# Self-attention output projection contracted over two packed tiles, and the context visits one step earlier

## The diff under test

The 16 used partitions of each head are copied by 16 transfers a batch (`pack`) from `attT` into `attP`, two full tiles of 128 partitions, and the output projection contracts over these two with `woT`, loaded and transposed like the other weights, in place of four tiles with the zero-padded `woP`. The projection `op` moves from step 34 to 35 and k2 and k3 from 35 to 34; in the first stage `op` gets a slot of its own, so there are 28 slots. The context visits go from steps 1, 4, 7, 10 to 0, 3, 6, 9, and the chunks of row maxima with them; some steps of the next batch's attention (S_AT) and of the feed-forward part move by one or two. In the first stage some fold work moves to slot 4, and the first load of feed-forward weights goes behind the spread of queries and keys. The semaphore counts that follow from this, and the evacuation of `woP`, change with it.

```diff
-PV_AT = {1: ((-1, 9), (-1, 10), (-1, 11), (-1, 12)), 4: ((0, 0), (0, 1), (0, 2)), 7: ((0, 3), (0, 4), (0, 5)), 10: ((0, 6), (0, 7), (0, 8))}
+PV_AT = {0: ((-1, 9), (-1, 10), (-1, 11), (-1, 12)), 3: ((0, 0), (0, 1), (0, 2)), 6: ((0, 3), (0, 4), (0, 5)), 9: ((0, 6), (0, 7), (0, 8))}
 SUM_AT = 2
...
-CHUNK_PLAN = {1: (0, 0, 2), 2: (1, 1, 1), 3: (1, 1, 1), 4: (1, 1, 2), 5: (1, 1, 1), 6: (1, 1, 1), 7: (1, 1, 2), 8: (1, 1, 1), 9: (1, 1, 1), 10: (1, 1, 2)}
+CHUNK_PLAN = {1: (1, 1, 1), 2: (1, 1, 1), 3: (1, 1, 2), 4: (1, 1, 1), 5: (1, 1, 1), 6: (1, 1, 2), 7: (1, 1, 1), 8: (1, 1, 1), 9: (1, 1, 2), 10: (1, 1, 0)}
 PIECES = {}
...
 HS_LINK = (7, 14)
-S_AT = (11, 13, 14, 16, 17, 19, 21, 22, 24, 26, 27, 29)
+S_AT = (11, 13, 15, 16, 18, 19, 21, 22, 24, 26, 28, 29)
 T_LAG = 3
...
-A_PE = plan(x1T=2, kq=3, v=5, **{f"t{n}": S_AT[n] + T_LAG for n in range(GROUPS)}, **{f"pv{g}": S_AT[3 * g + 2] + T_LAG + 1 for g in range(4)},
-            **{f"s{n}": S_AT[n] for n in range(GROUPS)}, k0=33, k1=33, op=34, k2=35, k3=35, x2T=37)
-D_PE = plan(out0=8, out1=9, x3T=38, gu0=40, gu1=41, gu2=43, gu3=44, hT0=46, dn0=47, hT1=48, dn1=50)
-A_ACT = plan(x1=1, x1T=2, kq=3, parts=5, v=5, **{f"e{n}": S_AT[n] + 1 for n in range(GROUPS)}, **{f"t{n}": S_AT[n] + T_LAG for n in range(GROUPS)},
-             **{f"pv{g}": S_AT[3 * g + 2] + T_LAG + 1 for g in range(4)}, k0=33, k1=33, k2=35, k3=35, x2=36, x2T=37)
-D_ACT = plan(x3=13, xq=35, x3T=38, g0=40, g1=41, g2=43, g3=44, hq0=45, hT0=46, hq1=47, hT1=48)
+A_PE = plan(x1T=2, kq=3, v=5, **{f"pv{g}": S_AT[3 * g + 2] + T_LAG + 1 for g in range(4)}, **{f"t{n}": S_AT[n] + T_LAG for n in range(GROUPS)},
+            **{f"s{n}": S_AT[n] for n in range(GROUPS)}, k0=33, k1=33, k2=34, k3=34, op=35, x2T=37)
+D_PE = plan(out0=7, out1=8, x3T=36, gu0=40, gu1=41, gu2=43, gu3=44, hT0=46, dn0=47, hT1=48, dn1=50)
+A_ACT = plan(x1=1, x1T=2, kq=3, parts=5, v=5, **{f"e{n}": S_AT[n] + 1 for n in range(GROUPS)}, **{f"pv{g}": S_AT[3 * g + 2] + T_LAG + 1 for g in range(4)},
+             **{f"t{n}": S_AT[n] + T_LAG for n in range(GROUPS)}, k0=33, k1=33, k2=34, k3=34, x2=36, x2T=37)
+D_ACT = plan(x3=13, xq=34, x3T=36, g0=40, g1=41, g2=43, g3=44, hq0=45, hT0=46, hq1=47, hT1=48)
 A_DVE_FIRST = plan(**{f"r{n}": S_AT[n] + 2 for n in range(GROUPS)})
-A_DVE = plan(lna=0, kq=4, **{f"m{n}": S_AT[n] for n in range(GROUPS)}, k0=33, k1=33, op=34, k2=35, k3=35)
-D_DVE = plan(out=9, lnf=14, u0=40, u1=41, hs0=42, u2=43, u3=44, hs1=45, dn0=47, dn1=50)
+A_DVE = plan(lna=0, kq=4, **{f"m{n}": S_AT[n] for n in range(GROUPS)}, k0=33, k1=33, k2=34, k3=34, op=35)
+D_DVE = plan(out=8, lnf=14, u0=40, u1=41, hs0=42, u2=43, u3=44, hs1=45, dn0=47, dn1=50)
 A_POOL = plan(lna=0, parts=6, **{f"n{n}": S_AT[n] + 2 for n in range(GROUPS)}, lnb=35)
...
 FIRST_DVE[17] += ["k1"]
-FIRST_DVE |= {18: ["k2"], 19: ["op", "k3"]}
+FIRST_DVE |= {18: ["k2"], 19: ["k3"], 20: ["op"]}
 FIRST_PE[16] += ["k0"]
...
 FIRST_ACT[17] += ["k1"]
-FIRST_PE |= {18: ["pv3", "k2"], 19: ["op", "k3"], 20: ["x2T"]}
-FIRST_ACT |= {18: ["pv3", "k2"], 19: ["x2", "k3"], 20: ["x2T"]}
-SLOTS = 27
+FIRST_PE |= {18: ["pv3", "k2"], 19: ["k3"], 20: ["op"], 21: ["x2T"]}
+FIRST_ACT |= {18: ["pv3", "k2"], 19: ["k3"], 20: ["x2"], 21: ["x2T"]}
+SLOTS = 28
 FOLD_SETS = 3
...
 FOLD_DVE = 6
-FIRST_QUERIES = 21
-FIRST_CHUNKS = {22 + n: range(7 * n, min(7 * n + 7, NPC)) for n in range(5)}
+FOLD_AT[4] = [(1, 1), (0, 3), (1, 0), (1, 2)]
+FOLD_AT[5] = []
+FOLD_AT[6] = []
+FIRST_QUERIES = 22
+FIRST_CHUNKS = {23 + n: range(7 * n, min(7 * n + 7, NPC)) for n in range(5)}
 FF_TOT_AT = {6: 0, 11: 1, 16: 2}
 FF_T_AT = {10: 0, 15: 1, 20: 2}
-FOLDS_FIRST = (4, 20)
+FOLDS_FIRST = (4, 19, 20, 21)
 FF_DVE_AT = {5: [(0, "sum")], 6: [(0, "scale")], 10: [(1, "sum")], 11: [(1, "scale")], 15: [(2, "sum")], 16: [(2, "scale")]}
...
         wvT = sb("wvT", [P, KT, DM])
-        woP = sb("woP", [P, 4, DM])
+        woT = sb("woT", [P, KT, DM])
         M = sb("M", [P, KT, NH * DC])
...
         small_w["wv"] = acc[0][:, 0:512].rearrange("p (t n) -> p t n", t=2)
-        small_wo = acc[1][:, :].rearrange("p (t h d) -> p t h d", t=2, h=NH)
+        small_w["wo"] = acc[0][:, 512:1024].rearrange("p (t n) -> p t n", t=2)
         ff_w = [probs[:, 4, :], probs[:, 5, :]]
...
                                 sp.dma_start(wide[HD * r:HD * (r + 1), :, :], parts[part]).then_inc(kq_spread, 16)
+            def pack(b, g):
+                if g == 0:
+                    sp.wait_ge(side_full[A_BANK["op"]], a_at(b - 1, "op"))
+                sp.wait_ge(side_out[A_BANK[f"pv{g}"]], a_at(b, f"pv{g}"))
+                for hl in range(4):
+                    row = 64 * (g % 2) + HD * hl
+                    sp.dma_start(attP[row:row + HD, g // 2, :], attT[HP * hl:HP * hl + HD, g, :]).then_inc(att_packed, 16)
...
             load_x(0, 0)
-            for name, w in (("wq", wq), ("wk", wk), ("wv", wv)):
+            for name, w in (("wq", wq), ("wk", wk), ("wv", wv), ("wo", wo)):
                 sp.dma_start(small_w[name], w.rearrange("(t p) n -> p t n", p=P)).then_inc(w_loaded, 16)
-            sp.wait_ge(cst, 9)
-            for t in range(2):
-                sp.dma_start(small_wo[:, t, :, 0:HD],
-                             wo[t * P:(t + 1) * P, :].rearrange("p (h d) -> p h d", h=NH)).then_inc(w_loaded, 16)
             fold_loads(0)
-            ff_loads(0)
             fold_loads(1)
             spread(0)
+            ff_loads(0)
+            fold_loads(2)
             for tab, src in ((cos_s, cos_t), (sin_s, sin_t)):
...
             load_kv(0)
-            fold_loads(2)
             for m in range(1, 3):
                 fold_loads(m + 2)
+                if m == 2:
+                    pack(0, 0)
                 ff_loads(m)
...
                 fold_loads(hp)
+                pack(0, hp - 4)
             sp.wait_ge(fold_mn, NH // 2)
...
                         spread(b + 1)
+                    if q == 1 and not last(b):
+                        pack(b + 1, 0)
+                        pack(b + 1, 1)
+                    if q == 2 and not last(b):
+                        pack(b + 1, 2)
+                        pack(b + 1, 3)
                     if q == 2 and b + 2 < NB:
...
             pool.memset(negp[:, :], -0.5).then_inc(cst, 1)
-            pool.memset(small_wo, 0.0).then_inc(cst, 1)
             pool.memset(causal[:, :], 0.0).then_inc(cst, 1)
             pool.memset(identb[:, :], 0.0).then_inc(cst, 1)
-            pool.wait_ge(cst, 6)
+            pool.wait_ge(cst, 5)
             pool.affine_select(out=ident[:, :], in_=ident[:, :], compare_op=ALU.not_equal, fill=1.0,
...
                         act.wait_ge(add_dve, at(add_dve, 0, gq * N_DVE + gt - N_POOL))
+                if t == 0 and has_next:
+                    q_highs(nb, nq)
                 m = tile_rows(t)
...
                     act.activation(probs[0:m, slot(b, q, t), s * QC:(s + 1) * QC], p_sc[0:m, s, :], ACT.Exp).then_inc(p_ready[s], 1)
-                if t == 0 and has_next:
-                    q_highs(nb, nq)
-                if t == 2 and not (first(b) and q == 0):
+                if t == 1 and not (first(b) and q == 0):
                     pv_evac(*((b, q - 1) if q else (b - 1, NQ - 1)))
...
                 ins.then_inc(wt_out, 1)
-            act.wait_ge(wt_full, 3)
-            evac(wvT[:, :, :], p_side[:, 0, :]).then_inc(wt_out, 1)
-            for n in range(2):
-                act.wait_ge(wt_full, 4 + n)
-                evac(woP[:, 2 * n:2 * n + 2, :], p_side[:, (3 + n) % 2, :]).then_inc(wt_out, 1)
+            for n, dst in ((2, wvT), (3, woT)):
+                act.wait_ge(wt_full, n + 1)
+                evac(dst[:, :, :], p_side[:, n % 2, :]).then_inc(wt_out, 1)
             def ff_transposed(m):
...
                 n = q * NK + t
+                if t == 0 and has_prev:
+                    add(pb_, pq, NK - 1)
                 for name in A_DVE_FIRST.get(n, ()) if not last(b) else ():
                     a_side(b + 1, 1 - bp, name)
-                if t == 0 and has_prev:
-                    add(pb_, pq, NK - 1)
                 if t == 0 and has_next:
...
                     o = a_bank("op")
-                    pe.wait_ge(side_out[A_BANK["pv3"]], a_at(b, "pv3"))
+                    pe.wait_ge(att_packed, at(att_packed, b, 256))
                     for tt in range(TT):
-                        for g in range(4):
-                            ins = pe.matmul(o[:, tt * DM:(tt + 1) * DM], attT[:, g, tt * P:(tt + 1) * P], woP[:, g, :],
-                                            start=g == 0, stop=g == 3)
+                        for kt in range(KT):
+                            ins = pe.matmul(o[:, tt * DM:(tt + 1) * DM], attP[:, kt, tt * P:(tt + 1) * P], woT[:, kt, :],
+                                            start=kt == 0, stop=kt == KT - 1)
                     ins.then_inc(side_full[A_BANK["op"]], 1)
...
-            pe.wait_ge(cst, 12)
-            pe.wait_ge(w_loaded, 80)
-            for n, name in enumerate(("wq", "wk", "wv")):
```

(21 more changed lines are left out.)

## What the kernel has to compute

```python
x = x + attn(layernorm(x), wq, wk, wv, wo)
x = x + xattn(layernorm(x), ctx_512, Wq, w_kc_q, w_kc_kv, W_qr, W_kr, Wo)
x = x + ffn(layernorm(x), w_gate, w_up, w_down)

def attn(x, wq, wk, wv, wo):              # x: (8, 256, 256)
    q, k, v = ((x @ w.T).reshape(B, S, 16, 16) for w in (wq, wk, wv))
    scores = einsum('bqhd,bkhd->bhqk', q, k) / sqrt(16)
    att = softmax(where(causal, scores, -inf))
    out = einsum('bhqk,bkhd->bqhd', att, v).reshape(B, S, 256)
    return out @ wo.T                     # the output projection
```

## Where the time went without the edit

| | |
|---|---|
| Time, median of 3 runs | 1605.97 us (1605.27 to 1609.3) |
| The profiled execution | 1608.38 us, span 1606.6 us |
| TensorE (PE), busy share of the span | 94% |
| GpSimd (POOL) | 68% |
| VectorE (DVE) | 60% |
| ScalarE (ACT) | 54% |
| DMA engines | 46.64 MB, mean 29 GB/s |
| Chain of waits that ended last | PE 79%, DVE 7%, issue 7%, ACT 4% |

### Profiler output for the unedited kernel

One profiled execution on the slowest core, in us unless ns is written; L12 is line 12 of the kernel. 1 busy time (PEld: TensorE's weight loads), 2 busy tenths in 40 slices (PEclk: granted clock), 3 DMA queues, 4 the chain that ended last, 5 costly groups with the idle time before them and its releaser, 6 DMA issues.

```text
span 1606.6 us, 23484 instructions
## 1 busy us (share of the span) xinstructions
PE 1508.5 (94%) x7664; PEld 923.9 (58%) x7678; DVE 961.9 (60%) x1883; ACT 873.3 (54%) x1932; POOL 1090.0 (68%) x1023
## 2 busy tenths in 40 slices
PE   5798999999999999999999999999999999999996
PEld 3454555666655656566655656566665656555543
DVE  3334566656667566756657566766657576765635
ACT  2452466555755466555755476555655476554552
POOL 1450787668856887668856887668866887666771
PEclk9798999999999999999999999999999999999997
DMA  7730401013010400004010400004000400000000
GB/s 142 141 96 8 62 8 24 8 18 43 8 24 14 60 8 24 8 19 48 8 25 14 60 8 25 7 11 57 8 24 14 60 8 8 8 14 7 8 7 14
DMA packets 77460, 46.64 MB, mean 29 GB/s; under 512 B 41372, under 2 KB 73116, under 8 KB 77340
## 3 DMA queue, kind: packets, MB, share of 16 engines
q1 hardware_dynamic: 77340, 45.14, 16.0%
HBM read 25.86 MB, written 2.22 MB: 17 GB/s over the span
## 4 chain that ended last, share of the span: by engine, by line
PE 79%; DVE 7%; issue 7%; ACT 4%; DMA 1%; POOL 1%; SPq 1%; DVEq 0%; ACTq 0%; POOLq 0%
PE p_pv L1622 23%; PE p_mx L1595 12%; PE p_sc L1612 10%; PE p_sc L1613 9%; DVE pmax L1213 3%; PE p_side L1536 3%; PE p_mx L1584 2%; PE p_side L1446 2%; PE p_side L1475 2%; PE p_mx L1631 2%; PE p_side L1504 2%; PE p_side L1437 1%; ACT ps L808 1%; ACT probs L940 1%; PE p_side L1455 1%
## 5 line engine op out<-in xcount | busy, mean ns | idle before, releaser
L1213 DVE TENSOR_REDUCE pmax<-p_mx 128x1 f32<-128x402 f32 x1024 | 544.2, 569 | 381.9 <-PE p_mx L1595 370.3
L680 POOL TENSOR_TENSOR acc<-acc,probs 128x512 f32<-128x512 f32 x512 | 639.3, 1279 | 74.0 <-ACT probs L940 72.5
L940 ACT ACTIVATE probs<-p_sc 128x512 f32<-128x512 f32 (+1 forms) x832 | 471.9, 596 | 355.5 <-PE p_sc L1613 350.7
L1622 PE MATMUL p_pv<-probs,kv 128*64 128x512 f32 (+1 forms) x1664 | 387.1, 602 | 0.0
L1612 PE MATMUL p_sc<-Q,K 128*128 128x512 f32 (+1 forms) x832 | 366.0, 440 | 7.7 <-ACT probs L940 6.1
L1595 PE MATMUL p_mx<-K,Q 128*128 128x402 f32 x1024 | 328.0, 366 | 14.6 <-DVE pmax L1213 12.3
L1613 PE MATMUL p_sc<-Q,K 128*128 128x512 f32 (+1 forms) x832 | 328.7, 395 | 0.0
L1595 PEld LDWEIGHTS p_mx<-K,Q 128*128 128x128 f32 x1024 | 182.2, 188 | 186.8 <-issue 108.8
L1622 PEld LDWEIGHTS p_pv<-probs,kv 128*64 128x64 f32 (+1 forms) x1664 | 108.4, 137 | 207.8 <-issue 181.8
L649 POOL TENSOR_TENSOR ps<-ps,s_inv 128x512 f32<-128x512 f32 x96 | 119.4, 1244 | 123.1 <-DVE s_inv L1122 122.5
L1612 PEld LDWEIGHTS p_sc<-Q,K 128*128 128x128 f32 (+1 forms) x832 | 153.6, 185 | 58.5 <-ACT probs L940 23.5
(11 more groups left out here) (288 smaller groups left out, 1624.5 us busy)
## 6 DMA issues: line engine op xcount, KB each, us to landing
lent<-attT SPq DMA_DIRECT2D x88, 128.0 KB, 5.3
sums<-r_dram SPq DMA_DIRECT2D x62, 128.0 KB, 2.9
lent<-k_rest SPq DMA_DIRECT2D x40, 128.0 KB, 6.7
kv_in<-in_ctx_dram SPq DMA_DIRECT2D x8, 384.0 KB
x_in<-in_x_dram SPq DMA_DIRECT2D x8, 256.0 KB, 3.4
out_dram<-xn SPq DMA_DIRECT2D x7, 256.0 KB, 2.2
probs<-in_L_xattn_Wq_dram SPq DMA_DIRECT2D x12, 128.0 KB, 2.3
probs<-in_L_xattn_Wo_dram SPq DMA_DIRECT2D x12, 128.0 KB, 2.4
```

Source lines behind the costliest of these rows:

```text
L680: pool.tensor_tensor(a[:, cs], a[:, cs], probs[:, slot(b, q, t), cs], ALU.add).then_inc(add_pool[s], 1)
L940: act.activation(probs[0:m, slot(b, q, t), s * QC:(s + 1) * QC], p_sc[0:m, s, :], ACT.Exp).then_inc(p_ready[s], 1)
L1213: dve.tensor_reduce(pmax[q % 2][:, c // 4, c % 4:c % 4 + 1], m_bank("mx", b, q, c)[:, 0:CH], AX.X, ALU.max).then_inc(m_out[M_BANK["mx", b, ...
L1622: ins = pe.matmul(p_pv[s * DC:(s + 1) * DC, :], kv[bp][0:m, t, 0:DC], probs[0:m, slot(b, q, t), s * QC:(s + 1) * QC], start=t == 0, stop=t ...
```

## Expected

The prediction took TensorE to bound the kernel from the second batch on. It summed 1606 - 14.5 (projection) - 2 (first transposes) - 7 (hole) + 1 (slot) - 2 (visits) to about 1581 us, range 1570 to 1595.

## On the chip

Change in run time: -1.1%.

The changed kernel takes 1589.16 us (median; 1586.43 to 1594.97) against 1607.63 us of the kernel before, measured beside it: a ratio of 0.9891, 95% interval 0.9856 to 0.9926, so 18.5 us less. The profiled execution of it took 1586.95 us, span 1585.1 us, against a span of 1606.6 us before.

A forecast was written before the change was run, and what follows sets the result against it.

The forecast's parts named there:

- TensorE sets the pace of the loop: Loop from the second batch: TensorE busy 178.55 of 184 us, so work taken off it comes straight off the time.
- 14.5 us for the projection in eight batches: Packed output projection: half of 16 instructions a batch go, at 0.227 us each, saving 1.8 us a batch, 14.5 us overall.
- the wait for these transfers: Sixteen small packing transfers a batch: claimed to wait on the DMA queue, not on TensorE; no time charged.
- 2 us for moving the visits and the chunks one step earlier: Attention in the loop: context visits and chunks one step earlier give earlier row maxima, saving 2 us.
- 8 us net from the first stage: First stage: savings of 2 us and 7 us, less about 1 us of cost.
- 2 us for earlier first transposes: Start of first stage: plain rows of wo and half its transposes, without the padded load, save about 2 us.
- 7 us for filling the hole ahead of the spread of queries and keys: First stage: feed-forward load behind the spread and fold work in TensorE's 8.5 us idle hole save 7 us.
- 1 us for the extra slot: First stage: the additional slot costs about 1 us.
- The way to the other side: Later projection blocks ACT 3.5 us in each of seven batches, first stage DMA-bound: about 1616 us; chance of slower 0.07.

## Afterwards

### Why the prediction was right in its total and wrong in two terms

The main cause of the measured 18.5 us (21.5 us between the two profiled executions) is twofold, and both parts lie in the loop of batches; the first stage gave nothing. About half is the packed output projection, about half the new order of context visits and attention steps. Counted from the first scores of the loop to the end of the span, the kernel before took 1443.4 us, the new projection under the old order 1432.4 us, the changed kernel 1421.9 us: 11.0 us and 10.5 us. These are single profiled executions. By the median times the kernel with the new projection and the old order took 12.0 us more than the changed one (1601.14 against 1589.16 us), and its loop began 4.5 us later, so the share of the order may be nearer 7.5 us.

- **TensorE sets the pace of the loop, so work taken off it comes off the time: right.** The prediction halved the sixteen instructions a batch, 0.227 us each. The projection's busy time fell from 29.0 to 17.0 us. The packed projection alone shortened a batch from 181.57 to 179.90 us, against the predicted 1.8 us. Issuing its matmuls twice in seven batches brought 1.69 us a batch back, and 10.0 us in the time.
- **14.5 us for the projection in eight batches: too much by 3.5 us.** In the loop, with seven projections, it was 11.0 us. The share of the first batch (about 1.9 us) was never gained: there the eight instructions left took 3.75 us, as much as the sixteen before (3.72 us), since TensorE had stood still for 2.88 us waiting for the packing transfers and ran them at half its clock. The prediction had put the wait for these transfers on the DMA queue and not on TensorE; that holds in the loop, where TensorE never waits for them, and not in the first batch. With the last transfers issued earlier the same eight took 1.99 us.
- **2 us for moving the visits and the chunks one step earlier: wrong, 7.5 to 10.5 us with the attention steps moved too.** It was priced by earlier row maxima alone. TensorE's waits for those fell from 20.6 to 8.4 us in the loop, but the waits for the exponentials of attention, 13.4 us, went too. And it isn't a gain of the visits: with the packed projection a batch took 179.90 us with both orders old, 184.14 with the new visits and the old attention steps, 183.19 the other way round and 179.26 us with both new. In the two mixed orders TensorE waits 30.3 and 23.8 us ahead of the attention scores for ACT, which has not yet emptied the bank; with both old it is 13.1 us, with both new none. Of the 10.5 us, 3.1 lie in the first batch, 3.9 in the last, and 3.4 between them, where a steady batch gains 0.64 us. Which of the moved pieces does it there was not taken apart.
- **8 us net from the first stage: wrong, nothing.** The prediction took 2 us for earlier first transposes and 7 us for filling the hole ahead of the spread of queries and keys, less 1 us for the extra slot. The lead came: 2.4 us at the first transposes, and 7.0 us by the transposes of the gate weights (69.12 us against 76.14). But the loop began at 163.2 us in both kernels. The prediction priced what was sped up in front and not the new dependence behind it: the projection now waits for transfers, and these stood on an in-order queue behind the loads of the last fold (ready at 103.14, issued at 111.32 us). Behind the late projection ACT stood 9.64 us in a layernorm, and TensorE 4.47 us for the evacuation that ACT had next. With the transfers issued ahead of those loads the loop began at 158.7 us; with ACT's layernorm put behind the evacuations too it began at 153.9 us and the kernel took 1577.86 us, 0.981 of the kernel before. So these two waits, and the low clock behind them, held the lead back. The 9.3 us by which the loop then began earlier are even more than the lead: with both waits gone the clock was 1.00 between 125 and 130 us, where the kernel before had 0.50.
- **The way to the other side, ACT blocked by the later projection for a whole step of 3.5 us in each of seven batches, 24.5 us: it exists and is smaller.** In each of seven batches TensorE waits 1.4 us more for the layernorm, 9.7 us in all. The wait has a second price: in four of the seven batches the granted clock fell around it to 0.89 over 15 us (as between 455 and 470 us), which is an estimate of up to 1.7 us each time (0.11 of the 15 us); with both orders old it stayed at 1.00 there. So part of what the new order gains is paid back; how much was not tested. At the same step of the projection the wait was 9.8 us with the new visits and the old attention steps, 2.2 us with the old visits, and absent with both orders old, so it comes with the new visits as much as with the later step.

The prediction of 1581 us came within about 8 us of the measured 1589 because a term of 8 us that didn't come and one of 2 us that was 7.5 to 10.5 stood against each other. That the total fell so near was luck.

### What to carry to other kernels

Price a new transfer on an in-order queue by what is queued ahead of it when its data is ready, and each engine's program by what stands behind the instruction that must wait: a lead won early reaches the end only if no such place lies between. Where two streams of steps are interleaved, try the move as a whole too: here half of it cost 3.3 to 4.2 us a batch, the whole gained 0.64. Compare kernels stage by stage, from the same first instruction, before giving one cause the difference in time.

### What the runs showed of the hardware

TensorE's granted clock fell at the waits of the first stage (0.50 between 115 and 119 us, at the end of a wait of 2.88 us, in the changed kernel; 1.00 from 100 to 140 us where both waits were taken away), and the matmuls behind a wait then took about twice as long: 3.75 against 1.99 us for the same eight. The Trainium skill ("TensorE: Matmul & The Clock Gate", "What's actually happening") tells of two states, 1.2 and 2.4 GHz, the lower one after idling; these rows agree, 0.50 being the lower state. How long the low clock lasted moved between kernels with the same first stage: between 120 and 140 us the mean was 0.80 in one, behind waits of 2.88 and 4.47 us, and 0.64 in another, behind 4.66 and 4.48 us, and the loop began at 163.2 and 167.7 us. So two kernels with the same first stage left it 4.5 us apart, and a difference of that size in the whole time says little of a change in the loop.

The packing transfers themselves, 16 KB each, landed 1.8 us after their issue (median; 1.7 to 3.5) and took 0.59 us of the queue each (median); in the loop TensorE did not wait for them in the changed kernel.
